# Weight preparation placed between the routed chunks, graph preparation behind it, one routed chunk moved into the expert tiles

### What is the reference?

```python
x = x + gnn(layernorm(x), adj)        # touches nodes 0-24 only
x = x + ffn(layernorm(x))

# gnn: five groups g of nodes (25, 9, 7, 6, 6 of the first 25)
A = adj_g + I;  dinv = deg(A) ** -0.5
norm_adj = dinv[:, :, None] * A * dinv[:, None, :]
h   = relu(norm_adj @ (x_g @ W1[g]) + b1[g])         # 128 -> 256
out = relu(norm_adj @ (h @ W2[g]) + b2[g])           # 256 -> 128
fused[:, idx] += softmax(fusion_w)[g] * out

# ffn, E=8, D=128, H=512, N=16384 tokens (ffn normalises its input again)
logits = xt @ Wr + br
top_p, top_idx = top_k(softmax(logits), 2); weights = top_p / sum(top_p)
h = gelu((xn * ln_g[e] + ln_b[e]) @ W1[e] + b1[e])
y = h @ W2[e] + b2[e]
out = sum over the two chosen experts of weight * y
```

### What does the change do?

- The weights are loaded ahead of the graph's inputs; small ones are issued by ScalarE's queue. The graph's data move to `zs`, `ss`, `hs`, `pay` and `gpost`, so weights and graph no longer share a buffer.
- The experts' weights 0 to 2 are prepared among chunks 0 to 2, 3 to 7 behind them, and four blocks are stored ahead of the graph's nodes. Graph statistics come behind chunk 1, degrees and adjacency behind the table of tiles; all 25 normalised nodes are made by ScalarE. The graph's packs are loaded just before the first rows.
- Chunk 3 gets its logits before the first tile, but choice, pair, ranks, slots and scatter are made within the tiles (nodes 81 to 104 are scattered beside tiles 7 to 18).
- Both square roots of a chunk are taken in one visit of ScalarE: the second is of var*(1+eps)+eps^2, worked out by VectorE ahead of both, and its reciprocal alone gives the row's factor.
- z is copied from PSUM by ScalarE, at the unit's start, and no longer by VectorE; VectorE now takes a pack's output (`take_o`) ahead of the split of the hidden row and not behind it.
- Later chunks shift: chunk 4's routing starts at tile 4 (was 0), the last chunk's at 44 (was 41), and the graph's nodes are scattered two for each tile.

```diff
-HALVES = [2 if c == 4 else 1 for c in range(NC)]
+HALVES = [2 if c in (3, 4) else 1 for c in range(NC)]
...
+XG_PARTS = sum(len(r) for r in GROUPS) + 1
 STAGES = [(2, 0, 28), (3, 28, 52), (4, 52, PHASE), (NC - 1, PHASE, TILES + AHEAD)]
-ROUTE = {4: 0, 5: 22}
-END = 41
+ROUTE = {4: 4, 5: 22}
+END = 44
 SUM_AT = {19: 0, 27: 1, 31: 2, 35: 3, 39: 4}
-NODES_AT = {1 + k: range(81 + 2 * k, 83 + 2 * k) for k in range(12)}
-NODES_AT.update({26 + k: range(105 + 2 * k, min(107 + 2 * k, 128)) for k in range(12)})
-NODES_AT.update({38 + k: range(15 + k, 16 + k) for k in range(10)})
-NODES_AT.update({END + 10 + k: range(k, k + 1) for k in range(15)})
-PADS_AT = END + 17
-TABLE_AT = {1: 1, 2: 12}
-RANKS_AT = {4: 10, 5: 17}
+NODES_AT = {7 + k: range(81 + 2 * k, 83 + 2 * k) for k in range(12)}
+NODES_AT.update({29 + k: range(105 + 2 * k, min(107 + 2 * k, 128)) for k in range(12)})
+NODES_AT.update({41 + k: range(15 + 2 * k, 17 + 2 * k) for k in range(5)})
+NODES_AT.update({END + 10 + k: range(2 * k, min(2 * k + 2, 15)) for k in range(8)})
+PADS_AT = END + 14
+TABLE_AT = {1: 3, 2: 14}
+RANKS_AT = {3: 1, 4: 12, 5: 17}
 UNITS = 2 * RING
...
-        xn = split_w[:, 0:NG * D].rearrange("p (i d) -> p i d", d=D)
-        at0 = NG * D
-        adjs = split_w[:, at0:at0 + NG * NG]
-        at0 += NG * NG
-        acomp = split_w[:, at0:at0 + OFF2[5]]
-        at0 += OFF2[5]
-        nt_sb = split_w[:, at0:at0 + OFF2[5]]
+        low_nodes = CHUNKS[EARLYC][1]
+        adjs = zs[:, :, :].rearrange("p a n -> p (a n)")[:, 0:NG * NG]
+        acomp = ss[:, :, :, :].rearrange("p a k d -> p (a k d)")[:, 0:OFF2[5]]
+        hs_flat = hs[:, :, :, :].rearrange("p a c n -> p (a c n)")
+        nt_sb = hs_flat[:, 0:OFF2[5]]
+        assert OFF2[5] + 2 * D + 1 <= 4 * 4 * max(ROWS)
+
+        def xn(a, b):
+            if b <= low_nodes:
+                return pay[:, CHUNKS[EARLYC][0] + a:CHUNKS[EARLYC][0] + b, 0:D]
+            return gpost[:, 0, a - low_nodes:b - low_nodes, :]
...
+        b2_at = OFF2[5] + OFF2[5] % 2
+        b2f = hs_flat[0:E, b2_at:b2_at + D]
+        b2s = hs_flat[0:E, b2_at + D:b2_at + 2 * D].bitcast(F16).rearrange("p (t d) -> p t d", t=2)
...
+            sp.dma_start(w1f, W1.rearrange("e d h -> d e h")).then_inc(in_experts, 16)
+            for c in range(HC):
+                sp.dma_start(w2f[:, :, c, :], W2[:, c * 128:(c + 1) * 128, :].rearrange("e p d -> p e d"))\
+                    .then_inc(in_experts, 16)
+            load_chunk(2)
+            sp.wait_ge(consts, 1)
             for k, (a, b) in enumerate(((0, 9), (9, 17), (17, NG))):
                 sp.dma_start(pay[:, a:b, 0:D], x[:, a:b, :]).then_inc(in_graph[k], 16)
...
-            load_chunk(2)
-            sp.dma_start(w1f, W1.rearrange("e d h -> d e h")).then_inc(in_experts, 16)
-            for c in range(HC):
-                sp.dma_start(w2f[:, :, c, :], W2[:, c * 128:(c + 1) * 128, :].rearrange("e p d -> p e d"))\
-                    .then_inc(in_experts, 16)
...
-            load_chunk(3)
             sp.dma_start(gw1[:, :, :], gW1.rearrange("g d h -> d g h")).then_inc(in_gw, 16)
             sp.dma_start(gw2[:, :, :, :], gW2.rearrange("g (c p) d -> p g c d", c=2)).then_inc(in_gw, 16)
+            load_chunk(3)
...
-            sp.wait_ge(xn_done, 2)
-            write_group(0)
-            sp.wait_ge(xg_out, 16)
-            sp.wait_ge(nt_out, 16)
-            load_pack(0)
-            load_pack(1)
-            sp.dma_start(b2f, b2).then_inc(in_experts, 16)
-            for g in range(1, 5):
-                write_group(g)
-            load_chunk(4)
-            sp.wait_ge(xg_out, 16 * sum(len(r) for r in GROUPS))
-            sp.wait_ge(nt_out, 16 * 5)
-            sp.wait_ge(consts, 1)
...
-            for e in range(E):
+            for e in range(E // 2):
                 store_block(e)
+            sp.wait_ge(xn_done, 1)
+            for g in range(5):
+                write_x(g)
+            for e in range(E // 2, E):
+                store_block(e)
+            sp.wait_ge(xg_out, 16 * XG_PARTS)
+            load_chunk(4)
...
+            sp.wait_ge(nt_done, 1)
+            for g in range(5):
+                write_nt(g)
+            sp.wait_ge(nt_out, 16 * 5)
+            load_pack(0)
+            load_pack(1)
...
 
         @block.scalar
         def _(act):
+            with nc.allow_non_contiguous_dma(reason="small columns of scales and biases"):
+                act.dma_start(lng[:, :], ln_g.rearrange("e d -> d e")).then_inc(in_experts, 16)
+                act.dma_start(lnb[:, :], ln_b.rearrange("e d -> d e")).then_inc(in_experts, 16)
+            act.dma_start(b1f, b1).then_inc(in_experts, 16)
+            act.dma_start(b2f, b2).then_inc(in_experts, 16)
             act.wait_ge(consts, 1)
...
+            nc.scalar.activation(fstat[:, 3:4], epsc[:, :], ACT.Sqrt)
+
+            def roots(c):
+
+                act.wait_ge(var_ready, c + 1)
+                r, m = (c + 1) % 2, slice(0, CHUNKS[c][1])
+                nc.scalar.activation(ln[:, r, 1, m], ln[:, r, 0, m], ACT.Sqrt, bias=epsc[:, :])
+                nc.scalar.activation(ln[:, r, 4, m], ln[:, r, 3, m], ACT.Sqrt).then_inc(root_ready, 1)
 
...
+            def take_z(i):
+                p4 = 4 * ROWS[QUADS[i][0]]
+                act.wait_ge(z_ready, i + 1)
+                if i >= 2:
+                    act.wait_ge(h_ready, i - 1)
+                nc.scalar.activation(zs[:, i % 2, 0:p4], z_bank(i)[:, 0:p4], ACT.Copy).then_inc(zs_ready, 1)
+
...
-            root1(1)
+            roots(0)
+            start(0)
+            for k in range(2):
+                take_yT(k)
+                normalise(k + 2)
+            roots(1)
+            take_yT(2)
+            take_yT(3)
+            start(1)
+            weights_high(0)
+            for k in range(FIRST4[1], FIRST4[1] + 2):
+                take_yT(k)
+                normalise(k + 2)
+            gap_exp(0)
+            weights_high(1)
+            chunk_fours(1, 2)
+            roots(2)
+            start(2)
+            gap_exp(1)
+            chunk_fours(2)
+            weights_high(2)
             act.wait_ge(gvar_ready, 1)
             nc.scalar.activation(gln[:, 1, :], gln[:, 0, :], ACT.Sqrt, bias=epsc[:, :]).then_inc(groot_ready, 1)
-            gap_exp(0)
-            normalise(FIRST4[1])
-            normalise(FIRST4[1] + 1)
-            root2(1)
-            chunk_fours(1)
-            act.wait_ge(norm_ready, 1)
-            for j in range(NG // 2, NG):
-                last = nc.scalar.activation(xn[:, j, :], pay[:, j, 0:D], ACT.Identity, bias=gln[:, 5, j:j + 1],
-                                            scale=gln[:, 2, j:j + 1])
-            last.then_inc(xn_done, 1)
-            root1(2)
-            gap_exp(1)
-            normalise(FIRST4[2])
-            normalise(FIRST4[2] + 1)
-            root2(2)
-            chunk_fours(2)
-            act.wait_ge(deg_ready, 1)
-            nc.scalar.activation(deg[:, 3, :], deg[:, 2, :], ACT.Sqrt).then_inc(groot_ready, 1)
-            root1(3)
-            gap_exp(2)
-            normalise(FIRST4[3])
-            normalise(FIRST4[3] + 1)
-            root2(3)
-            for k in range(FIRST4[3], FIRST4[3] + 2):
-                take_yT(k)
-                normalise(k + 2)
-            act.wait_ge(xg_out, 16 * sum(len(r) for r in GROUPS))
-            act.wait_ge(nt_out, 16 * 5)
-            for e in range(E):
-                weights_high(e)
-                k = FIRST4[3] + 2 + e
-                if k < LAST4[3]:
-                    take_yT(k)
-                    if k + 2 < LAST4[3]:
-                        normalise(k + 2)
-            gap_exp(3)
+            weights_high(3)
             act.wait_ge(fmax_ready, 1)
             nc.scalar.activation(fus[:, :], fus[:, :], ACT.Exp, bias=fstat[:, 0:1], accum_out=fstat[:, 1:2])\
                 .then_inc(fexp_ready, 1)
+            gap_exp(2)
+            act.wait_ge(norm_ready, 1)
+            for j in range(NG):
+                last = nc.scalar.activation(xn(j, j + 1)[:, 0, :], pay[:, j, 0:D], ACT.Identity, bias=gln[:, 5, j:j + 1],
+                                            scale=gln[:, 2, j:j + 1])
+            last.then_inc(xn_done, 1)
+            for e in range(4, E):
+                weights_high(e)
+            roots(3)
+            act.wait_ge(deg_ready, 1)
+            nc.scalar.activation(deg[:, 3, :], deg[:, 2, :], ACT.Sqrt).then_inc(groot_ready, 1)
+            start(3)
+            chunk_fours(3)
             act.wait_ge(in_gw, 16 * 5)
...
             def before(u):
+                if u % 4 == 2 and u // 4 < NQ:
+                    take_z(u // 4)
...
                 r = u - 2 * END
-                if r == 2:
-                    root1(NC - 1)
-                if r == 4:
-                    root2(NC - 1)
+                if r == 3:
+                    roots(NC - 1)
...
             def beside(t):
+                if t == 2:
+                    gap_exp(EARLYC - 1)
...
-            for c in range(1, EARLYC):
```

(225 more changed lines are left out.)

24 lines of the change are left out of this document (1 added, 23 removed).

### Where does the old version spend its time?

One profiled execution on the slowest core, in us unless ns is written; L12 is line 12 of the kernel. 1 busy time (PEld: TensorE's weight loads), 2 busy tenths in 40 slices (PEclk: granted clock), 3 DMA queues, 4 the chain that ended last, 5 costly groups with the idle time before them and its releaser, 6 DMA issues.

```text
span 817.8 us, 27365 instructions
## 1 busy us (share of the span) xinstructions
PE 666.7 (82%) x9263; PEld 612.7 (75%) x9263; DVE 578.5 (71%) x1794; ACT 520.3 (64%) x1054; POOL 414.3 (51%) x524
## 2 busy tenths in 40 slices
PE   2446369618999998999867896699999999999994
PEld 1334234117899988798867796589999999999994
DVE  3876643847777598877748885467777877788774
ACT  3565522216665565765666675478888888888883
POOL 4055763024563243467773576465655655565553
PEclk9767555559999999999996999999999999999998
DMA  9980832266678699798996889999898999899960
GB/s 231 277 251 30 247 102 101 102 247 194 166 199 273 203 244 274 208 297 243 249 325 214 288 280 287 327 403 402 272 380 291 338 390 391 256 385 395 338 204 0
DMA packets 127378, 210.67 MB, mean 258 GB/s; under 512 B 28924, under 2 KB 86029, under 8 KB 127040
## 3 DMA queue, kind: packets, MB, share of 16 engines
q1 hardware_dynamic: 111296, 189.03, 70.6%
q0 software_dynamic: 16000, 20.61, 9.4%
HBM read 206.52 MB, written 32.75 MB: 293 GB/s over the span
## 4 chain that ended last, share of the span: by engine, by line
PE 61%; DVE 13%; DMA 10%; ACT 5%; issue 5%; SPq 4%; POOL 0%; POOLq 0%; ACTq 0%; DVEq 0%
PE bank L1128 7%; PE bank L1127 7%; PE bank L1129 7%; PE bank L1142 7%; PE bank L1143 7%; PE bank L1144 6%; DMA pay<-go 5%; PE bank L968 3%; PE bank L911 3%; PE bank L956 3%; DVE stat L1256 3%; SPq L523 2%; PE bank L1044 2%; PE bank L990 2%; PE bank L1138 2%
## 5 line engine op out<-in xcount | busy, mean ns | idle before, releaser
L820 ACT ACTIVATE pay<-bank 128x512 f32<-128x512 f32 x312 | 187.2, 600 | 145.2 <-PE bank L1129 143.1
L656 POOL DMA_INDIRECT out<-pay x156 | 168.7, 1082 | 203.3 <-DVE pay L1608 98.1
L1597 DVE SCALAR_TENSOR_TENSOR split_w<-pay,split_w 128x512 f16<-128x512 f32 x312 | 216.0, 696 | 72.5 <-ACT split_w L825 71.8
L825 ACT ACTIVATE split_w<-pay 128x512 f16<-128x512 f32 x312 | 194.4, 624 | 0.0
L617 POOL DMA_INDIRECT pay_rows<-pay,slot x128 | 131.5, 1028 | 76.3 <-DVE slot L1392 38.6
L1127 PE MATMUL bank<-pay,stage 128*128 128x128 f16 x728 | 136.0, 222 | 16.5 <-DVE split_w L1597 8.8
L650 POOL TENSOR_SCALAR pay<-pay 128x127 f32<-128x127 f32 x158 | 92.5, 586 | 90.7 <-DMA pay<-pay_rows 84.8
L1128 PE MATMUL bank<-pay,stage 128*128 128x128 f16 x728 | 136.3, 224 | 0.0
L1129 PE MATMUL bank<-pay,stage 128*128 128x128 f16 x728 | 135.6, 221 | 0.0
L1144 PE MATMUL bank<-stage,split_w 128*128 128x128 f16 x728 | 131.3, 219 | 0.0
L1143 PE MATMUL bank<-stage,split_w 128*128 128x128 f16 x728 | 131.3, 219 | 0.0
(11 more groups left out here) (228 smaller groups left out, 1686.4 us busy)
## 6 DMA issues: line engine op xcount, KB each, us to landing
stage<-w_blocks SPq DMA_DIRECT2D x182, 544.0 KB
split_w<-w_blocks SPq DMA_DIRECT2D x130, 544.0 KB
pay<-pay_rows SPq DMA_DIRECT2D x158, 66.5 KB, 5.7
w_blocks<-split_w SPq DMA_DIRECT2D x8, 512.0 KB
pay<-in_x SPq DMA_DIRECT2D x2, 1280.0 KB, 8.6
out<-pay POOLq DMA_INDIRECT x156
stage<-in_L_ffn_W SPq DMA_DIRECT2D x1, 2048.0 KB
stage<-in_L_ffn_W SPq DMA_DIRECT2D x4, 512.0 KB
```

The lines of the kernel that those rows point to most:

```text
L656: nc.gpsimd.indirect_dma_start(out=out_rows, out_offset=bass.IndirectOffsetOnAxis(ap=prow[s][:, TOKEN:TOKEN + 1].bitcast(I32), axis=0), in ...
L820: nc.scalar.activation(hid[v % 4], hid_bank[v % 3][:, :], ACT.Gelu, scale=1.0 / S4096).then_inc(gelu_ready, 1)
L825: nc.scalar.activation(hh[v % 4], hid[v % 4], ACT.Copy, scale=S64).then_inc(high_ready, 1)
L1597: V.scalar_tensor_tensor(out=hl[v % 4], in0=hid[v % 4], scalar=S64, in1=hh[v % 4], op0=ALU.mult, op1=ALU.subtract).then_inc(split_ready, 1)
```

### What were the times without the change?

| | |
|---|---|
| time, median of 3 (lowest to highest) | 815.77 us (814.79 to 817.4) |
| the profiled execution | 819.54 us, span 817.8 us |
| PE, PEld, DVE busy | 666.7, 612.7, 578.5 us |
| ACT, POOL busy | 520.3, 414.3 us |
| PE busy, granted TensorE clock at 100-120 us | 13.84 of 20 us, 0.50 |
| PE busy, granted TensorE clock at 250-300 us | 48.73 of 50 us, 1.00 |
| PE busy at 600-800 us | 200.00 of 200 us |
| mean DMA rate of the page | 258 GB/s |

### Faster or slower?

Change in run time: -4.6%.

The kernel after takes 779.69 us (median of 4; 775.82 to 785.92), the kernel before, in the same series, 816.59 us (814.79 to 823.09). The ratio is 0.9542, with a 95% interval of 0.9457 to 0.9626: 31 to 44 us less. The profiled execution took 778.02 us, its span 776.3 us.

A forecast was written before the change was run, and what follows sets the result against it. Bound taken: the chain to the first expert tile, through TensorE's weights and VectorE's choices. Ahead of that tile 25 + 8 + 11 - 5 - 14 - 5 = 20 us, within tiles 6: 815.8 - 26 = 790 us, range 771 to 804.

The forecast's parts named there:

- 20 us before the first tile: Ahead of the first expert tile: 25 + 8 + 11 - 5 - 14 - 5, so that tile starts 20 us earlier.
- 6 us within the tiles: Within the tiles: 7 us from z and about 3 from the last chunk, about 4 lost to choices; net 6 us less.
- Half of the experts among the chunks, and the logits: 25 us: TensorE's 41.7 us weights stretch: with four experts left, at about 4.06 us of matmuls each, and logits gone, about 25 us go.
- The choice of nodes 81 to 104 moves into the tiles, 8 us: VectorE between TensorE's weights and the first tile: choosing and pairing these nodes moves into the tiles, 8 us less.
- VectorE's lighter path ahead of the weights, 11 us, less 5 us of waiting early for the weights: VectorE ahead of the weights' stretch: loses some 17 us, gains about 6 of weights, 11 less; waits about 5 early.
- Statistics and adjacency behind the table, 14 us, and 5 us for the packs: Behind the table, ahead of the first tile: statistics and adjacency add about 14 us, the packs' DRAM round trip about 5.
- z on ScalarE, 7 us, and 4 us for the choices in the tiles: Within the tiles: half of TensorE's 14.0 us wait for z's copy saved, 7 us; the choices cost about 4 us.
- The last chunk three tiles later, 3 us: Late tiles: the later start should save about 3 of the 7.4 us VectorE waited for the accumulated rows.

### Why was the prediction right, and where its sum was wrong?

It forecast 790 us, 26 us less, from 20 us before the first tile and 6 us within the tiles. The kernel took 779.69 us, 36.9 us less. The direction and the place were right. At the first tile the gain was 40.3 us, twice the term; within the tiles it was about 1 us, not 6.

**The main cause** is that the fourth chunk's routing (nodes 81 to 104) and the graph's degrees and adjacency left the path to the first tile. In a kernel with all weights prepared in one block behind the third chunk, putting this work back ahead of the tiles moved the first GELU from 141.4 to 174.7 us and the whole from 782.44 to 808.94 us. The chunks ahead of the weights grew by 16.6 us, since VectorE's work stood in the chain there (busy 69.8 us against 57.1 us), and the weights' stretch by 18.0 us, through logits between the experts and the choice ahead of the last split. Behind the last weight the moved work costs something: that stretch takes 28.4 us where the kernel before had 19.0 us, since its chain now goes through the fourth chunk's statistics, the adjacency and its way to DRAM. Net that is about 25 of the 40 us (16.6 + 18.0 - 9.4). The other 8 of the 33 us belong to the experiment, which loads the graph's packs (its rows and adjacency in groups) later than the kernel before did. How the 25 us divide between the chunk and the graph's work was not tested.

The sum, by stretch. The kernel with all weights behind the chunks stands for the kernel after, whose first GELU comes within 0.6 us of it (us shorter, minus for longer):

```
                                                   forecast   measured
up to the first weight matmul (108.4 to 76.7)          6        31.7
weights and choice (52.3 to 33.8)                     33        18.5
behind the last weight (19.0 to 28.4)                -19        -9.4
```

**Half of the experts among the chunks, and the logits: 25 us.** This step failed. Of the 25 us, 16 are four experts at 4.06 us each; the other 9 can only be the fourth chunk's logits. With all eight experts behind the chunks again the first GELU came at 141.4 us against 142.0 us, so the interleaving was worth nothing at the end. The last weights were split 8 us earlier (102.4 against 110.5 us), but SyncE's queue was held until 103.7 us by the stores of the graph's nodes, and the first tile's weights were loaded from DRAM at 115.2 against 115.5 us. The adjacency was still 4.5 us ahead when its first write was issued (121.2 against 125.7 us) and 1 us behind when it had landed (132.5 against 131.4 us): the writes, issued right behind 3.3 MB of weight loads, took up to 9.24 us to land; issued some 6 us after those loads they took at most 3.86 us. By the Trainium skill, DMA: Bandwidth & Descriptors, section Queues, rings and completion order, a DMA engine consumes descriptors in ring order; the trace agrees, with these two durations. The logits' 9 us did go: the experts' matmuls took 41.7 us of the path before and 32.6 us in one block without the logits.

**The choice of nodes 81 to 104 moves into the tiles, 8 us.** Right in size for the kernel before, where it stood between the last weights: with all of that chunk's work put back, the weights' stretch was 18 us longer, of which choice and pairing took about 8 us. But alone, ahead of the tiles of the kernel after, it costs nothing (first GELU 141.4 us), since VectorE waits 16.9 us for the first packs there.

**VectorE's lighter path ahead of the weights, 11 us, less 5 us of waiting early for the weights.** This is the term that was mis-sized most: 6 us were counted and the stretch became 31.7 us shorter. VectorE's work in it fell by 16.3 us (73.5 to 57.1 us), near the 17 us that were counted as leaving; its waits for TensorE's ranks fell from 17.7 to 4.1 us, and those 13.6 us were not in the sum at all. Its work and its waits together fill 104 of the 108.4 us and 73 of the 76.7 us. The early wait for the weights did come in the kernel after, as 6.8 us.

**Statistics and adjacency behind the table, 14 us, and 5 us for the packs.** Counted too dear: this stretch grew from 19.0 to 28.4 us, 9.4 and not 19 us. Moving the adjacency and its store still earlier gained 2 us at the first tile.

**What is left at the first tile.** ScalarE's order (a chunk's roots and normalisation ahead of the last chunk's exponential) was worth 4.3 us alone and 3.1 us beside the rest. A kernel with that order and the fourth chunk's work both as before had its first transpose 4.5 us ahead of the kernel before, although its packs came late: its chunks reached the weights at 96.3 and not 108.4 us. Load order, joined roots and the graph's nodes on ScalarE are in those 12 us, which were not taken apart; in that kernel VectorE still waited 9.4 us for ranks, against 17.7 us before. With the roots taken apart in the kernel after, the first GELU did not move (141.7 us).

**z on ScalarE, 7 us, and 4 us for the choices in the tiles.** From tile 0 to tile 40 the kernel before took 233.5 us and the kernel after 232.0 us. Neither size is shown. Two kernels with the fourth chunk's work ahead of the tiles and z on ScalarE took 226.8 and 229.0 us, but all that they gain on the kernel before lies in the first eight tiles, where the next chunk's routing also starts four tiles later than it did. The two kernels that differ from these only in having the fourth chunk's work in the tiles and the graph's behind the weights took 230.8 and 237.3 us, so the fourth chunk's work as a whole costs 4 to 8 us there. Taking the choice and the pairing alone out of the tiles shortened nothing (234.2 us). With z back on VectorE and a pack's output taken behind the split, the kernel after took 244.8 us, 12.8 us more. So that pair of edits carries more than was counted, where VectorE also routes the fourth chunk.

**The last chunk three tiles later, 3 us.** The wait went, and the gain was lost again. In the kernel before, the chain goes for 14.44 us through the load of the accumulated rows, and the kernel after leads by 9 us more at tile 44. But its last chunk, three tiles later, also gives the last table only 35.6 us earlier than before (448.6 against 484.3 us), and SyncE's queue needs that table before it issues the padding rows, from tile 58 in both kernels. In the kernel after, the queue had issued its last load at 440.86 us, waited 7.4 us for the table and issued the padding (L527) at 449.10 us. In the kernel before, the table was there and the padding (L523) followed at once. In this order, the load of the accumulated rows before, the queue after, its wait, and the queue before:

```profile
415.59 14.44 DMA pay<-go
```

```profile
440.86 0.33 SPq L492 DMA_DIRECT2D split_w<-w_blocks  x1
449.10 2.39 SPq L527 DMA_DIRECT2D pay_rows<-padding  x4
```

```profile
SPq L348 <- DVE steps L1522: 7.4, 1, 7.4
```

```profile
486.64 0.34 SPq L494 DMA_DIRECT2D split_w<-w_blocks  x1
487.49 2.15 SPq L523 DMA_DIRECT2D pay_rows<-padding  x4
```

The largest lines of the chain of waits, 440 to 500 us after, have that queue's padding on top:

```profile
by line: SPq L527 23.4%; issue 14.2%; DMA split_w<-w_blocks 12.4%; SPq L348 9.5%; DVE split_w L1607 6.2%; SPq L491 6.1%; SPq L492 5.0%; SPq L488 4.9%; PE bank L1140 2.2%; PE bank L1139 2.2%; PE bank L1141 1.9%; PE bank L1155 1.6%; PE bank L
```

That the shift is worth nothing was read from the two traces; it was not undone by itself.

The two errors, 20 us too little ahead of the tiles and 5 us too much within, partly cancelled, and ahead of the tiles the errors of three stretches did so too. The pair of profiled executions lies 41.5 us apart and the medians 36.9 us. So it is in part luck that 790 us was only 10 us off.

### What carries over to other kernels?

Price moved work by the stretch it leaves and the stretch it enters, not by its own duration: the fourth chunk's and the graph's work was worth 34.6 us where it left and cost 9.4 us where it went. Count the waits that a stretch loses as well as its work; here 13.6 us of VectorE's waits for ranks had been left out. Before counting an interleaving as a gain, ask what its result is next handed to; eight microseconds of earlier weights vanished in a queue of stores and loads. A lead made in the middle of a run is only kept if everything that the next stage needs comes earlier as well; here the queue that issues the padding rows stood 7.4 us for a table that came later.

### What had not been expected of the hardware

Five small writes from SBUF to DRAM (0.42 MB in all) took 8.1 to 9.2 us to land when they were issued right behind six weight loads of 544 KB, and 3.2 to 3.9 us when they were issued about 6 us later. In the kernel after:

```profile
DMA to landing us min/median/max: 8.1/8.3/9.2
```

and in the kernel with all weights behind the chunks:

```profile
DMA to landing us min/median/max: 3.2/3.4/3.9
```

The kernels with the choice ahead of the tiles and with the roots taken apart repeat the first (8.8 to 9.6 and 8.6 to 9.5 us), the one with ScalarE's order as before repeats the second (3.2 to 3.9 us). With the five writes ahead of the weight loads, but right behind four block stores of 512 KB and a chunk's load, they took 5.7 to 10.7 us. So a store that the next stage needs paid for the bulk transfers issued just in front of it, loads or stores, here about 5 us.
